# A four-layer graph network on one core: in each attention step the mask product opens the PSUM bank and the score product closes it, and the preparation of the first batch's weights is spread over its tiles

## The chip, the cores and the metric

The kernel runs on one core of a Trainium2 chip. The metric is the device time of one launch in microseconds (us), of which lower is better; the figure for a kernel is the median over several runs. One further execution was recorded by the hardware profiler, and every row quoted here comes from it. A time in a row is counted from the start of that execution's span.

## What is computed

There are 32 graphs (batches) of 512 nodes with 256 features, a dense adjacency `adj` of 512x512 for each, and four residual layers. Each layer normalizes, applies ReLU, and adds its result to `x`:

```
h = relu(layernorm(x)); x = x + L0(h, adj)   # agg = adj @ h + eps*h; 256 -> 1024; RMS norm; SiLU; 1024 -> 256
h = relu(layernorm(x)); x = x + L1(h, adj)   # sigmoid attention, times adj, rows divided by their sum
h = relu(layernorm(x)); x = x + L2(h, adj, adj)
h = relu(layernorm(x)); x = x + L3(h, adj)   # D^-1/2 adj D^-1/2 (h W) + b

def L2(h, edge, adj_mask):                   # 8 heads of 32 features
    q, k, v = split(h @ Wq.T), split(h @ Wk.T), split(h @ Wv.T)
    scores = q @ k.T / sqrt(32) + edge * W_e[head]
    scores = where(adj_mask | eye, scores, -inf)
    return merge(softmax(scores) @ v) @ Wo.T
```

## The kernel before, in words

Each engine has its own hand-written instruction stream, and semaphores are the only order between engines. A batch passes through two halves: the **front** (layers 0 and 1) and the **back** (layers 2 and 3). `phases(t, tf, nx)`, written once for each engine, interleaves the back of batch `t`, the front of batch `tf` and the first steps of batch `nx`. The program is `phases(None, 0, 1)`, which does only the front of batch 0, then `phases(0, 1, 2)`, then a hardware loop of `phases(t, t+1, t+2)` for t from 1 to 29, then two calls that run out.

Inside `phases` a grid of steps `g = -4 ... 31` sets the order. At step g TensorE issues `scores` for attention step `i = g + 4`. There are 32 of these per batch, 8 heads by 4 row tiles: `h, n = divmod(i, 4)`. Each fills one of the two PSUM banks `SB_[i % 2]` (named "score" in the rows) with two products of 128x512. The first (line L1249) is queries by keys in a four-byte format, with weights from `qk_stack`. The second (L1250) is in bf16, with weights from `neg_mask`, and puts a very large value of the head's sign wherever `unlinked` says that there is no edge. VectorE (`bias`, L921) then adds the edge term and takes the row's extreme, ScalarE (`exps`, L606) takes exponentials into `prob`, and TensorE turns `prob` (L1259, bank "turn"). For i >= 2 `scores` waits on the semaphore `biased`, that is, until VectorE has read the bank.

`qk_stack` is filled by 4 small DMAs per head from the SP queue (L280), after VectorE has written the low parts of queries and keys. TensorE waits on their semaphore, `stacked`, at the first row tile of each head, before both products.

In the front, each of the four row tiles n of layer 0 goes through this chain:

- `hidden` (TensorE, 256 to 1024 in two halves c, banks `FB[0]` and `FB[1]`, named "front"),
- `square` (ScalarE, L546, row sums of squares),
- three small steps on GpSimd (L422 to L426),
- `hidden` on VectorE (L801, into `hid`),
- `tanh` (ScalarE, L553) and `silu` (VectorE, L807),
- `turn_hidden` (TensorE, L1119, back into the same bank),
- `hidden_hi` (ScalarE, L510) and `hidden_lo` (VectorE, L705), which split the result into `s_hi` and `s_lo`,
- `down` (TensorE, L1066 to L1068, 1024 to 256, in four quarters).

Tile n starts at step 8n - 4, so the TensorE products of tile n + 1 stand in the queue behind the turns of tile n, and the first quarters of `down` for tile n behind those products.

Every matrix is split once into a high part (ScalarE, `hi`, L510) and a low part (VectorE, `lo`, L705). For W1 this is done before batch 0. For the others it is done within batch 0: ScalarE makes the high parts of W2, WL, W3 and the three projections in one go before the first `square`, and VectorE does all the rest (low parts, the signs and magnitudes of the head weights, eight 128x128 `neg_mask` tiles, the copies of two small shared products) in one go at step g = 3. TensorE waits for the last of it, `SETUP_DVE`, at step g = 6, before the first `down`. GpSimd's first work on batch 0 after its layer norm is `add_b2` (L413), which waits until all weights are loaded.

Of the kernel before, what the change touches and what calls it, by code (L numbers as in the profile page):

```python
# [13 lines left out]
P = 128  # L14
# [15 lines left out]
def gnn_kernel(nc, x, adj, adjT, maskT, W1, b1, rmsw, W2, b2, WL, WLn, bL, WqT, WkT, WvT, WoT, W3, b3, cols, out):  # L30
# [11 lines left out]
    with ExitStack() as ctx:  # L42
# [163 lines left out]
        SETUP_W1, SETUP_DVE = 15, 42  # L206
# [16 lines left out]
        Q1_STEP, K1_STEP = 0, 3  # L223

# [283 lines left out]
        def _(act):  # L508
# [24 lines left out]
            def square(tf, n, c):  # L533
# [12 lines left out]
                act.activation(aside[:, :], FB[c][:, :], ACT.Square, accum_out=ss[:, n, c:c + 1]).then_inc(squared, 1)  # L546
# [8 lines left out]
            def hidden_hi(tf, n, c):  # L555
# [6 lines left out]
                hi(s_hi[:, 4 * c:4 * c + 4, :].rearrange("p f n -> p (f n)"), FB[c][:, :]).then_inc(s_hi_ready, 1)  # L562
# [58 lines left out]
            def phases(t, tf, nx):  # L621
# [10 lines left out]
                for g in GRID:  # L632
                    if f:
# [48 lines left out]
            act.wait_ge(w_loaded, N_W)  # L682
            hi(w2_hi[:, :, :], region[:, 2048:4096].rearrange("p (k n) -> p k n", k=FT)).then_inc(setup_act, 1)
            hi(wl_hi[:, :, :], wl_stage).then_inc(setup_act, 1)
            hi(w3_hi[:, :, :], w3_stage).then_inc(setup_act, 1)
            hi(wp_hi[:, :, :, :], wp_raw[:, :, :, :]).then_inc(setup_act, 1)
            phases(None, 0, 1)
# [8 lines left out]
        def _(dve):  # L696
# [28 lines left out]
            def prepare_rest():  # L725

                dve.wait_ge(setup_act, 5)
                done(lo(w2_lo[:, :, :], region[:, 2048:4096].rearrange("p (k n) -> p k n", k=FT), w2_hi[:, :, :]))
                done(lo(wl_lo[:, :, :], wl_stage, wl_hi[:, :, :]))
                done(lo(w3_lo[:, :, :], w3_stage, w3_hi[:, :, :]))  # L730
                done(lo(wp_lo[:, :, :, :], wp_raw[:, :, :, :], wp_hi[:, :, :, :]))
                for w, sgn, mag in ((cst[:, 8:16], t8, t8b), (cst[:, 6:8], t2, t2b)):
# [6 lines left out]
                done(dve.reciprocal(q_scale, t2c))  # L739
                for h in range(H):  # L740
                    done(dve.tensor_scalar(neg_mask[:, h, :], ident[:, :], t8[:, h:h + 1], -BIG, ALU.mult, ALU.mult))
                dve.wait_ge(setup_pe, 1)
                for c in range(2):
                    done(dve.tensor_copy(wa[:, c, :], SB_[c][:, 0:D]))
# [48 lines left out]
            def hidden(tf, n):  # L793
# [5 lines left out]
                for c in range(2):  # L799
                    cs = slice(N * c, N * c + N)  # L800
                    dve.scalar_tensor_tensor(out=hid[:, cs], in0=FB[c][:, :], scalar=rms[:, n:n + 1], in1=rmsw_b[:, cs],  # L801
# [8 lines left out]
            def hidden_lo(tf, n, c):  # L810
                dve.wait_ge(s_hi_ready, at(tf, 8, 2 * n + c + 1))
                f = slice(4 * c, 4 * c + 4)
                lo(s_lo[:, f, :].rearrange("p f n -> p (f n)"), FB[c][:, :],
# [158 lines left out]
            def phases(t, tf, nx, prepare=None):  # L972
# [5 lines left out]
                for g in GRID:  # L978
# [14 lines left out]
                    if prepare is not None and g == 3:  # L993
                        prepare()
# [68 lines left out]
        def _(pe):  # L1063
# [259 lines left out]
            def phases(t, tf, nx, shared=None):  # L1323
# [62 lines left out]
                if f:  # L1386
                    turn(tf)
# [57 lines left out]
```

## Time and profile before

| | |
|---|---|
| median of 3 runs | 3686.64 us (3686.24 to 3687.06) |
| the profiled execution's own time | 3683.56 us |
| its span, first to last instruction | 3681.6 us |
| mean granted TensorE clock over the span | 0.992 of full speed |
| busy share: TensorE products, weight loads, VectorE, ScalarE, GpSimd | 96%, 68%, 72%, 62%, 21% |

The busy share of TensorE is an average over a first stretch of 113 us in which only the front of batch 0 runs, 31 nearly equal stretches of 112 us, and a last one of some 94 us with only the back of batch 31. Products are pipelined: a row's duration is its latency, and the distance from one start to the next tells what a product costs in a stream.

### The profile page before, as it was taken

How to read it: one execution, taken by the hardware profiler on the slowest of the kernel's cores; microseconds unless marked ns; L12 is line 12 of the kernel's file. 1: busy time of each engine (PE TensorE's matmuls, PEld its weight loads, DVE VectorE, ACT ScalarE, POOL GpSimd, SP SyncE). 2: the span in 40 equal slices, each digit the busy share in tenths (PEclk: the TensorE clock that was granted, in tenths of full speed). 3: DMA queues.
4: the chain of work that ended last, by engine and by line, in shares of the span. 5: the costliest groups of instructions: out<-in, count | busy, mean ns of one | idle time of the engine just before them, and what ended most of it. 6: DMA issues, size and time to landing. Idle time of an engine off the chain costs nothing.

```text
span 3681.6 us, 68425 instructions
## 1 busy us (share of the span) xinstructions
PE 3536.5 (96%) x19886; PEld 2496.9 (68%) x20108; DVE 2646.7 (72%) x6474; ACT 2288.2 (62%) x5062; POOL 772.0 (21%) x1611
## 2 busy tenths in 40 slices
PE   6999999999999999999999999999999999999997
PEld 4666667666677666676666776666776666766664
DVE  5777777777777777777777777777777777777764
ACT  3666566665676665666656766656666656666564
POOL 1122221222221222212222212222112222122210
PEclk8999999999999999999999999999999999999999
DMA  2232222232232332232322323322323222223212
GB/s 88 58 92 79 70 76 73 70 92 69 69 86 52 92 85 70 68 80 63 92 69 70 85 56 87 89 72 63 90 53 92 76 70 78 70 73 92 69 53 63
DMA packets 166940, 275.09 MB, mean 75 GB/s; under 512 B 23908, under 2 KB 59876, under 8 KB 166760
## 3 DMA queue, kind: packets, MB, share of 16 engines
q1 hardware_dynamic: 166760, 273.45, 27.9%
q14 instruction: 160, 1.31, 0.1%
q8 instruction: 20, 0.33, 0.0%
HBM read 122.37 MB, written 16.78 MB: 38 GB/s over the span
## 4 chain that ended last, share of the span: by engine, by line
PE 52%; issue 14%; DVE 14%; ACT 9%; POOL 6%; DMA 2%; SPq 2%; POOLq 0%; DVEq 0%; ACTq 0%; another core or an unknown queue 0%
PE turn L1259 8%; PE value L1274 7%; PE front L1066 6%; PE score L1249 5%; PE front L1067 5%; PE front L1068 5%; PE score L1250 3%; PE front L1096 3%; ACT pT L615 3%; POOL small L398 3%; DVE pT L845 3%; POOL x_out L464 2%; DMA qk_stack<-qk 2%; ACT prob L606 2%; PE front L1108 2%
## 5 line engine op out<-in xcount | busy, mean ns | idle before, releaser
L606 ACT ACTIVATE prob<-prob,small 128x512 f32<-128x512 f32 x1024 | 736.0, 719 | 398.8 <-DVE small L921 397.1
L921 DVE CUSTOM_DVE_ANT_0 prob<-score,adj_sb,drv 128x512 f32<-128x512 f32 x1024 | 760.0, 747 | 150.3 <-PE score L1250 89.0
L1259 PE MATMUL turn<-ident,prob 128*128 128x128 f32 x4096 | 614.9, 275 | 15.3 <-ACT pT L615 8.2
L1259 PEld LDWEIGHTS turn<-ident,prob 128*128 128x128 f32 x4096 | 485.2, 141 | 114.7 <-issue 27.9
L615 ACT ACTIVATE pT<-turn 128x512 f32<-128x512 f32 x768 | 447.3, 585 | 112.3 <-PE turn L1259 112.2
L1249 PE MATMUL score<-qk_stack 128*128 128x512 f32 x1024 | 493.6, 486 | 24.4 <-DMA qk_stack<-qk 12.3
L1066 PE MATMUL front<-w_hi,s_hi 128*128 128x256 f32 x1024 | 356.2, 348 | 12.1 <-DVE drv L746 7.3
L1250 PE MATMUL score<-unlinked,neg_mask 128*128 128x512 bf16 x802 | 313.3, 391 | 0.0
L705 DVE TENSOR_TENSOR s_lo<-front,s_hi 128x512 fp32r<-128x512 f32 x320 | 219.5, 686 | 129.1 <-ACT s_hi L510 129.1
L1067 PE MATMUL front<-w_lo,s_hi 128*128 128x256 f32 x1024 | 289.6, 283 | 0.0
L1068 PE MATMUL front<-w_hi,s_lo 128*128 128x256 f32 x1024 | 289.0, 282 | 0.0
L1066 PEld LDWEIGHTS front<-w_hi,s_hi 128*128 128x128 f32 x1024 | 197.7, 193 | 96.1 <-issue 62.2
L445 POOL TENSOR_TENSOR inv_x<-small,drv 128x128 f32<-128x128 f32 x256 | 94.7, 401 | 792.5 <-DVE small L937 792.5
L1274 PE MATMUL value<-pT,vals 128*32 128x512 f32 x2048 | 253.0, 600 | 5.2 <-issue 5.2
L1096 PE MATMUL front<-adjT_f,hid 128*128 128x512 f32 x512 | 234.5, 602 | 13.6 <-DVE adjT_f L782 11.4
L1300 PE MATMUL score<-prob,hb 128*128 128x512 f32 x512 | 234.7, 602 | 9.9 <-ACT hb L517 9.8
L801 DVE SCALAR_TENSOR_TENSOR hid<-front,small,rmsw_b 128x512 f32<-128x512 f32 x256 | 180.2, 746 | 86.3 <-POOL small L426 86.2
L422 POOL TENSOR_TENSOR small<-small 128x1 f32<-128x1 f32 x128 | 24.8, 194 | 1027.9 <-ACT aside L546 1027.9
L510 ACT ACTIVATE s_hi<-front 128x512 fp32r<-128x512 f32 x320 | 187.6, 586 | 74.4 <-PE front L1154 67.2
L930 DVE COPY pT<-turn 128x512 f32<-128x512 f32 x256 | 176.1, 688 | 74.8 <-PE turn L1259 73.0
L807 DVE SCALAR_TENSOR_TENSOR hid<-aside,hid 128x512 f32<-128x512 f32 x256 | 176.8, 691 | 73.1 <-ACT aside L553 73.0
L1249 PEld LDWEIGHTS score<-qk_stack 128*128 128x128 f32 x1024 | 194.9, 190 | 50.1 <-DVE small L921 27.2
(182 smaller groups left out, 7787.6 us busy)
## 6 DMA issues: line engine op xcount, KB each, us to landing
qk_stack<-qk SPq DMA_DIRECT2D x1024, 128.0 KB, 2.4
adjT_f<-in_adjT SPq DMA_DIRECT2D x32, 1024.0 KB, 5.3
adj_sb<-in_adj SPq DMA_DIRECT2D x32, 1024.0 KB, 7.4
prob<-in_adjT SPq DMA_DIRECT2D x32, 1024.0 KB, 5.3
x_new<-in_x SPq DMA_DIRECT2D x32, 512.0 KB, 4.0
out<-x_out SPq DMA_DIRECT2D x32, 512.0 KB, 3.0
pT<-in_W SPq DMA_DIRECT2D x2, 1024.0 KB, 11.4
rmsw_b<-in_rmsw SPq DMA_DIRECT2D x1, 512.0 KB
```

The source lines that it names most:

```text
L606: act.activation(prob[:, i % 8, :], prob[:, i % 8, :], ACT.Exp, bias=nmax[:, h, n:n + 1], scale=-1.0, accum_out=prsum[:, h, n:n + 1]).then ...
L615: act.activation(pT[:, h % HG, j, :], TB[k % 2][:, :], ACT.Copy).then_inc(pT_act, 1)
L921: dve.tensor_tensor_reduce(out=prob[:, i % 8, :], in0=SB_[i % 2][:, :], in1=adj_sb[:, n, :], scale=neg_w[:, h:h + 1], scalar=3e38, op0=ALU ...
L1066: pe.matmul(ps, a[0], b[0], start=start, stop=False)
L1067: pe.matmul(ps, a[0], b[1], start=False, stop=False)
L1068: return pe.matmul(ps, a[1], b[0], start=False, stop=stop)
L1096: last = pe.matmul(FB[d][:, :], h0[:, m, tile(d)], adjT_f[:, m, :], start=(m == 0), stop=(m == NT - 1))
L1249: pe.matmul(SB_[i % 2][:, :], qk_stack[:, h % 4, 0, tile(n)], qk_stack[:, h % 4, 1, :], start=True, stop=False)
L1250: pe.matmul(SB_[i % 2][:, :], neg_mask[:, h, :], unlinked[:, n, :], start=False, stop=True).then_inc(sc_ps, 1)
L1259: last = pe.transpose(TB[k % 2][:, tile(n)], prob[:, (4 * h + n) % 8, tile(j)], ident[:, :])
L1274: last = pe.matmul(VB[HD * h:HD * h + HD, :], vals[:, j, P * g + HD * h:P * g + HD * h + HD], pT[:, h, j, :], start=(j == 0), stop=(j == N ...
L1300: last = pe.matmul(SB_[d][:, :], hb[:, m, tile(d)], adjT_b[:, m, :], start=(m == 0), stop=(m == NT - 1))
```

## The change

Two things are edited.

In `scores` the bf16 mask product now comes first and opens the bank, and the score product closes it and signals VectorE. The waits for the bank, for `unlinked` and for the low parts stand ahead of the mask product; the wait for `stacked` stands between the two.

In batch 0 the preparation is cut into pieces that stand at chosen steps. ScalarE: W2 at g = 2, the other high parts at g = 10. VectorE: signs at g = -4, the low part of W2 at g = 3, the other low parts at g = 11, `neg_mask` at g = 19, the shared copies at g = 27. TensorE waits at g = 6 only for the low part of W2 (`SETUP_W2`), and for the rest before the turn of the back half. For batch 0 alone the odd tiles use the two "score" banks in place of the "front" banks, so `hidden` of tile n waits for the split of tile n - 2 and not of tile n - 1; the shared products move to the "turn" banks.

```diff
-        SETUP_W1, SETUP_DVE = 15, 42
+        SETUP_W1, SETUP_W2, SETUP_DVE = 15, 27, 42
...
+        def hidden_bank(tf, n, c):
+
+            return (SB_ if isinstance(tf, int) and tf == 0 and n % 2 else FB)[c]
...
+            def prepare_w2():
+
+                act.wait_ge(w_loaded, N_W)
+                hi(w2_hi[:, :, :], region[:, 2048:4096].rearrange("p (k n) -> p k n", k=FT)).then_inc(setup_act, 1)
+
+            def prepare_rest():
+                hi(wl_hi[:, :, :], wl_stage).then_inc(setup_act, 1)
+                hi(w3_hi[:, :, :], w3_stage).then_inc(setup_act, 1)
+                hi(wp_hi[:, :, :, :], wp_raw[:, :, :, :]).then_inc(setup_act, 1)
...
-            phases(None, 0, 1)
+            phases(None, 0, 1, {2: prepare_w2, 10: prepare_rest})
...
-            phases(None, 0, 1, prepare_rest)
+            phases(None, 0, 1, {-4: prepare_signs, 3: prepare_w2, 11: prepare_low, 19: prepare_masks, 27: prepare_shared})
...
             def hidden(tf, n, c):
-                if n:
+                if isinstance(tf, int) and tf == 0:
+                    if n > 1:
+                        pe.wait_ge(s_hi_ready, at(tf, 8, 2 * n + c - 3))
+                        pe.wait_ge(s_lo_ready, at(tf, 8, 2 * n + c - 3))
+                elif n:
 
                     pe.wait_ge(s_hi_ready, at(tf, 8, 2 * n + c - 1))
                     pe.wait_ge(s_lo_ready, at(tf, 8, 2 * n + c - 1))
...
             def scores(t, i):
                 h, n = divmod(i, NT)
-                if n == 0:
-                    pe.wait_ge(stacked[h % 4], at(t, 128, 64 * (h // 4 + 1)))
                 if i == 0:
                     pe.wait_ge(unlinked_ready, at(t, 1, 1))
 
                     pe.wait_ge(qk_lo_ready, at(t, 4, 2))
                 if i >= 2:
                     pe.wait_ge(biased, at(t, 32, i - 1))
-                pe.matmul(SB_[i % 2][:, :], qk_stack[:, h % 4, 0, tile(n)], qk_stack[:, h % 4, 1, :], start=True, stop=False)
-                pe.matmul(SB_[i % 2][:, :], neg_mask[:, h, :], unlinked[:, n, :],
+                pe.matmul(SB_[i % 2][:, :], neg_mask[:, h, :], unlinked[:, n, :], start=True, stop=False)
+                if n == 0:
+                    pe.wait_ge(stacked[h % 4], at(t, 128, 64 * (h // 4 + 1)))
+                pe.matmul(SB_[i % 2][:, :], qk_stack[:, h % 4, 0, tile(n)], qk_stack[:, h % 4, 1, :],
                           start=False, stop=True).then_inc(sc_ps, 1)
...
                     if shared is not None and g == 6:
-                        pe.wait_ge(setup_dve, SETUP_DVE)
+                        pe.wait_ge(setup_dve, SETUP_W2)
...
+                if shared is not None:
+                    pe.wait_ge(setup_dve, SETUP_DVE)
                 if f:
                     turn(tf)
```

On TensorE, at the start of a batch's attention in the loop (the first two attention steps, behind a product for the values), there stands before:

```order
L1068 MATMUL value<-wp_hi,bT_lo 128x256
L1242 ISA
L1246 REGISTER_ALU [waits unlinked_ready,stacked0]
L1249 MATMUL score<-qk_stack 128x512 [waits qk_lo_ready]
L1250 MATMUL score<-unlinked,neg_mask 128x512
L1249 MATMUL score<-qk_stack 128x512
L1250 MATMUL score<-unlinked,neg_mask 128x512
L1066 MATMUL value<-wp_hi,bT_hi 128x256
```

and now:

```order
L1090 MATMUL value<-wp_hi,bT_lo 128x256
L1270 REGISTER_ALU [waits unlinked_ready]
L1273 MATMUL score<-unlinked,neg_mask 128x512 [waits qk_lo_ready]
L1275 ISA
L1276 MATMUL score<-qk_stack 128x512 [waits stacked0]
L1273 MATMUL score<-unlinked,neg_mask 128x512
L1276 MATMUL score<-qk_stack 128x512
L1088 MATMUL value<-wp_hi,bT_hi 128x256
```

The wait for the stacking DMAs has moved from before both products to between them; the number of instructions is the same.

On VectorE, in batch 0 from the first tile's `s_lo` on, there stands before:

```order
L705 TENSOR_TENSOR s_lo<-front,s_hi 128x512 x2
L705 TENSOR_TENSOR w_lo<-pT,w_hi 128x2048
L705 TENSOR_TENSOR wl_lo<-pT,wl_hi 128x512
L705 TENSOR_TENSOR w_lo<-pT,w_hi 128x512
L705 TENSOR_TENSOR wp_lo<-wp_raw,wp_hi 128x1536
L733 TENSOR_SCALAR drv<-cst 128x8
```

After these come ten more small ones on `drv` (signs and magnitudes), the eight on `neg_mask`, four copies and sums of the shared products, and only then the second tile's `hid` (L801). Now there stands:

```order
L716 TENSOR_TENSOR s_lo<-front,s_hi 128x512 x2
L716 TENSOR_TENSOR w_lo<-pT,w_hi 128x2048
L823 SCALAR_TENSOR_TENSOR hid<-score,small,rmsw_b 128x512 x2
L829 SCALAR_TENSOR_TENSOR hid<-aside,hid 128x512 x2
L716 TENSOR_TENSOR s_lo<-score,s_hi 128x512 x2
L842 TENSOR_TENSOR x_in<-front,x_in 128x256
L777 BN_STATS small<-x_in 128x6
L716 TENSOR_TENSOR wl_lo<-pT,wl_hi 128x512
L716 TENSOR_TENSOR w_lo<-pT,w_hi 128x512
L716 TENSOR_TENSOR wp_lo<-wp_raw,wp_hi 128x1536
L823 SCALAR_TENSOR_TENSOR hid<-front,small,rmsw_b 128x512 x2
```

Of the preparation only the low part of W2 is left between the first tile's split and the second tile's `hid`; the three other low parts stand one tile later.

On ScalarE, in batch 0 from the last T_hi to the second tile's squares, before:

```order
L510 ACTIVATE T_hi<-front 128x512 x2
L510 ACTIVATE w_hi<-pT 128x2048
L510 ACTIVATE wl_hi<-pT 128x512
L510 ACTIVATE w_hi<-pT 128x512
L510 ACTIVATE wp_hi<-wp_raw 128x1536
L546 ACTIVATE aside,small<-front 128x512 x2
L553 ACTIVATE aside<-hid 128x512 x2
L510 ACTIVATE s_hi<-front 128x512 x2
```

and now:

```order
L514 ACTIVATE T_hi<-front 128x512 x2
L550 ACTIVATE aside,small<-front 128x512 x2
L557 ACTIVATE aside<-hid 128x512 x2
L514 ACTIVATE w_hi<-pT 128x2048
L514 ACTIVATE s_hi<-front 128x512 x2
L550 ACTIVATE aside,small<-score 128x512 x2
L557 ACTIVATE aside<-hid 128x512 x2
L514 ACTIVATE wl_hi<-pT 128x512
L514 ACTIVATE w_hi<-pT 128x512
L514 ACTIVATE wp_hi<-wp_raw 128x1536
L514 ACTIVATE s_hi<-score 128x512 x2
```

The four high parts no longer stand before the first squares; one stands before the first tile's split, three before the second tile's.

## Rows read from the trace of the kernel before

**Rows 1.** Waits of TensorE over nine batches, 1455 to 2463 us: total, times, longest.

```profile
PE score L1249 <- DMA qk_stack<-qk: 2.8, 9, 0.6
```

**Rows 2.** Timeline of TensorE, one batch's first attention steps: start, us, engine, line, operation.

```profile
1579.62 0.95 PE L1249 MATMUL score<-qk_stack 128*128 128x512 f32 x2 [0.26 <-DMA qk_stack<-qk]
...
1581.36 0.49 PE L1249 MATMUL score<-qk_stack 128*128 128x512 f32 x1
1581.70 0.39 PE L1250 MATMUL score<-unlinked,neg_mask 128*128 128x512 bf16 x1
...
1583.10 0.49 PE L1249 MATMUL score<-qk_stack 128*128 128x512 f32 x1 [0.34 <-DVE small L921]
```

**Rows 3.** Timeline of TensorE in the dense part of the same batch.

```profile
1596.26 0.60 PE L1259 MATMUL turn<-ident,prob 128*128 128x128 f32 x4
1596.62 0.48 PE L1249 MATMUL score<-qk_stack 128*128 128x512 f32 x1
1596.94 0.39 PE L1250 MATMUL score<-unlinked,neg_mask 128*128 128x512 bf16 x1
1597.16 0.60 PE L1259 MATMUL turn<-ident,prob 128*128 128x128 f32 x4
```

**Rows 4.** Timeline of TensorE's weight loads at the same place.

```profile
1596.59 0.19 PEld L1249 LDWEIGHTS score<-qk_stack 128*128 128x128 f32 x1
1596.93 0.10 PEld L1250 LDWEIGHTS score<-unlinked,neg_mask 128*128 128x128 bf16 x1 [0.15 <-issue]
1596.95 0.58 PEld L1259 LDWEIGHTS turn<-ident,prob 128*128 128x128 f32 x4
```

**Rows 5.** Timeline of TensorE in batch 0.

```profile
24.97 1.89 PE L1080 MATMUL score<-pT,cst 128*128 128x256 f32 x8
...
33.17 1.12 PE L1119 MATMUL front<-ident,hid 128*128 128x128 f32 x4 [5.98 <-DVE hid L807]
...
35.79 0.76 PE L1108 MATMUL front<-b_rows,ones_rows 128*128 128x512 f32 x1
...
48.81 0.58 PE L1066 MATMUL front<-w_hi,s_hi 128*128 128x256 f32 x1 [7.34 <-DVE drv L746]
```

**Rows 6.** Timeline of VectorE in batch 0.

```profile
30.98 1.41 DVE L801 SCALAR_TENSOR_TENSOR hid<-front,small,rmsw_b 128x512 f32<-128x512 f32 x2 [8.17 <-POOL small L426]
...
37.01 2.28 DVE L705 TENSOR_TENSOR w_lo<-pT,w_hi 128x2048 fp32r<-128x2048 f32 x1
...
40.78 1.76 DVE L705 TENSOR_TENSOR wp_lo<-wp_raw,wp_hi 128x1536 fp32r<-128x1536 f32 x1
...
44.80 2.53 DVE L741 TENSOR_SCALAR neg_mask<-ident,drv 128x128 bf16<-128x128 f32 x8
...
48.79 1.41 DVE L801 SCALAR_TENSOR_TENSOR hid<-front,small,rmsw_b 128x512 f32<-128x512 f32 x2
...
60.79 1.41 DVE L801 SCALAR_TENSOR_TENSOR hid<-front,small,rmsw_b 128x512 f32<-128x512 f32 x2 [3.40 <-POOL small L426]
...
71.85 1.41 DVE L801 SCALAR_TENSOR_TENSOR hid<-front,small,rmsw_b 128x512 f32<-128x512 f32 x2 [4.17 <-POOL small L426]
...
80.29 0.42 DVE L820 TENSOR_TENSOR x_in<-front,x_in 128x256 f32<-128x256 f32 x1 [1.42 <-PE front L1068]
```

**Rows 7.** Timeline of ScalarE in batch 0.

```profile
24.02 1.91 ACT L510 ACTIVATE w_hi<-pT 128x2048 fp32r<-128x2048 f32 x1 [2.27 <-DMA wo<-in_WoT]
...
28.25 0.57 ACT L546 ACTIVATE aside<-front 128x512 f32<-128x512 f32 x1
```

**Rows 8.** Timeline of GpSimd in batch 0.

```profile
24.07 2.80 POOL L413 TENSOR_TENSOR x_in<-x_new,b_b 128x256 f32<-128x256 f32 x4 [15.95 <-DMA wo<-in_WoT]
29.84 0.19 POOL L422 TENSOR_TENSOR small<-small 128x1 f32<-128x1 f32 x1 [2.98 <-ACT aside L546]
...
42.27 0.32 POOL L422 TENSOR_TENSOR small<-small 128x1 f32<-128x1 f32 x1 [11.33 <-ACT aside L546]
```

**Rows 9.** Busy time by engine in a stretch of batch 0, with the granted clock.

```profile
40.00:80.00 40.00, 28.47 (x153) 25.44 (x152) 22.55 (x50) 10.81 (x22) 2.92 (x9) 0.78 0.00 1
```

More of the change, by code:

```diff
@@ L723, in prepare_w1, with prepare_w2, prepare_low @@
                 assert step[0] == SETUP_W1, step[0]
-            def prepare_rest():
+            def prepare_w2():
+                dve.wait_ge(setup_act, 2)
+                done(lo(w2_lo[:, :, :], region[:, 2048:4096].rearrange("p (k n) -> p k n", k=FT), w2_hi[:, :, :]))
+                assert step[0] == SETUP_W2, step[0]
+            def prepare_low():
                 dve.wait_ge(setup_act, 5)
-                done(lo(w2_lo[:, :, :], region[:, 2048:4096].rearrange("p (k n) -> p k n", k=FT), w2_hi[:, :, :]))
                 done(lo(wl_lo[:, :, :], wl_stage, wl_hi[:, :, :]))
@@ L739, in prepare_rest, with prepare_masks, prepare_shared @@
                 done(dve.reciprocal(q_scale, t2c))
+            def prepare_masks():
                 for h in range(H):
                     done(dve.tensor_scalar(neg_mask[:, h, :], ident[:, :], t8[:, h:h + 1], -BIG, ALU.mult, ALU.mult))
+            def prepare_shared():
                 dve.wait_ge(setup_pe, 1)
                 for c in range(2):
-                    done(dve.tensor_copy(wa[:, c, :], SB_[c][:, 0:D]))
+                    done(dve.tensor_copy(wa[:, c, :], TB[c][:, 0:D]))
                 done(dve.tensor_copy(t2, VB[:, 0:2]))
@@ L800, in hidden @@
                     cs = slice(N * c, N * c + N)
-                    dve.scalar_tensor_tensor(out=hid[:, cs], in0=FB[c][:, :], scalar=rms[:, n:n + 1], in1=rmsw_b[:, cs],
+                    dve.scalar_tensor_tensor(out=hid[:, cs], in0=hidden_bank(tf, n, c)[:, :], scalar=rms[:, n:n + 1], in1=rmsw_b[:, cs],
                                              op0=ALU.mult, op1=ALU.mult).then_inc(hid_ready, 1)
@@ L992, in phases @@
                                 stats(tf, 1, f_norm, norm_tiles(0), x_in, n)
-                    if prepare is not None and g == 3:
-                        prepare()
+                    if g in prepare:
+                        prepare[g]()
                     if b and g >= 0 and g % 4 == DVE_TURN:
@@ L1107, in hidden @@
                     pe.wait_ge(T_lo_ready, at(tf, 2, c + 1))
-                pe.matmul(FB[c][:, :], ones_rows[:, c, :], b1_rows[:, :], start=True, stop=False)
+                pe.matmul(hidden_bank(tf, n, c)[:, :], ones_rows[:, c, :], b1_rows[:, :], start=True, stop=False)
                 for k in range(DT):
@@ L1111, in hidden @@
                         pe.wait_ge(T_lo_ready, at(tf, 2, k + 1))
-                    last = product(FB[c][:, :], (T_hi[:, k, tile(n)], T_lo[:, k, tile(n)]),
+                    last = product(hidden_bank(tf, n, c)[:, :], (T_hi[:, k, tile(n)], T_lo[:, k, tile(n)]),
                                    (w1_hi[:, k, cs], w1_lo[:, k, cs]), False, k == DT - 1)
@@ L1118, in turn_hidden @@
                 for f in range(4):
-                    last = pe.transpose(FB[c][:, tile(f)], hid[:, tile(4 * c + f)], ident[:, :])
+                    last = pe.transpose(hidden_bank(tf, n, c)[:, tile(f)], hid[:, tile(4 * c + f)], ident[:, :])
                 last.then_inc(f_turned, 1)
```

20 lines of the change are left out of this document (9 added, 11 removed).

## The prediction

> **What bounds the kernel now.** I read the busy shares first: TensorE stands at 96%, so a gain must come from what TensorE waits for, not from another engine's work. Then the waits of TensorE over nine batches of the loop. They are few and short; the one that this change is aimed at is the score product's wait for the stacking DMAs, 2.8 us in nine waits, 0.31 us once a batch [rows 1]. The timeline shows where it falls: at the first attention step of a batch, 0.26 us of idle TensorE in the batch shown [rows 2]. The reader is to see that both products of that step stand behind the wait, though the mask product needs nothing that the DMA brings.
>
> The other place is batch 0, where only one half runs and nothing covers a wait. TensorE waits 5.98 us for the first tile's `silu` and 7.34 us for the end of VectorE's preparation [rows 5]. The granted clock between 40 and 80 us is 0.78 of full speed [rows 9], that is, a mixture of the two levels.
>
> **The score pair in the loop.** First, what a product costs in a stream. Two score products with one mask product between them take 0.95 us where a score alone takes 0.49 [rows 2], so a pair costs 0.46 and a product 0.23. In the dense part a cycle of four transposes, score and mask is 0.90 long [rows 3]: 0.46 for the pair leaves 0.44, or 0.11 for a transpose.
>
> *The DMA wait.* The mask product can now run inside it. A wait of 0.31 us holds its 0.23, so the end of the pair moves 0.23 earlier. What hangs on it: `bias` of step 0, which is free at that time, then steps 2, 3 and 4, which wait for `bias`. The waits behind (0.34 at step 4 [rows 2]) hang on the same chain and move with it, so I carry the gain to the end of the batch: 31 batches by 0.23 = 7.1 us. The ends are 0, if a later wait swallows it, and 0.31 by 31 = 9.6.
>
> *The first load after a wait for VectorE.* Steps 2 and 4 start when VectorE has released the bank. There score start to mask start is 0.34 [rows 2], 0.11 more than the stream's 0.23: the load of `qk_stack`, 0.19 long, is partly bare. Now the mask's load stands there, 0.10 long [rows 4], so up to 0.09 is saved at each. The two are in series (`bias` of step 2 releases step 4): 0 to 0.18 per batch. I take the middle, 0.09, since step 2 starts as the product before it ends and may have had its load covered: 31 by 0.09 = 2.8 us.
>
> *In the stream.* 27 of a batch's 32 pairs follow transposes. The score's load starts with the last transpose, and its product follows; the mask's load is not brought forward but stands at 1596.93, after 0.15 of idle, 0.01 before its product at 1596.94. The load of the next transpose starts at 1596.95, 0.21 before its product, so a four-byte load is hidden behind a running mask product [rows 3, 4]. In the new order the mask's short load stands behind the last transpose and the score's behind the mask, where the transpose's load stands today. I count this edit at nothing. What hides it is the 0.23 of the mask's own stream against a load of 0.19. The bounds are what the rows resolve, 0.01 either way: 0.01 by 32 by 31 = 10 us of loss or gain.
>
> **Batch 0, tile by tile.** The gain is followed on `hid` of each tile [rows 6].
>
> *Tile 0.* ScalarE's squares stand behind 28.25 - 24.02 = 4.23 us of high parts [rows 7]. Without those, the squares could start when TensorE has finished the second half of `hidden`, just before 24.97 [rows 5]; they take 29.84 - 28.25 = 1.6 us for two, most of the first before that. GpSimd is then the later one: its add of `b2` ends at 24.07 + 2.80 = 26.87 [rows 8]. The norm steps start there in place of 29.84, and `hid` at 28.0 in place of 30.98: 2.9 us earlier. The signs, from 40.78 + 1.76 = 42.54 to 44.80, so 2.3 us, move in front of it and lie in VectorE's idle 8.17 us, of which 5.2 remain [rows 6].
>
> *Tile 1.* The same chain brings TensorE's `hidden` from 35.79 to about 32.8 [rows 5] and the norm steps from 42.27 to 39.3 [rows 8]. ScalarE's 1.9 us for W2 [rows 7] now delay the split of tile 0, but `hidden` of tile 1 no longer waits for that split (the other two banks), and `down` of tile 0 stands behind it on TensorE. The norm steps take 30.98 - 29.84 = 1.1, so `hid` of tile 1 is ready at 40.5. VectorE has by then the low part of W2 behind it (2.28 long, from 34.7 on). So `hid` starts at 40.5 in place of 48.79: 8.3 earlier. The 7.34 us wait on TensorE goes.
>
> *Tile 2.* In the old trace `down` of tile 0 starts with `hid` of tile 1 (48.81 and 48.79) and holds up the turns; now it is done before. That makes tile 2 ready some 2 us sooner after `hid` than the 60.79 - 48.79 = 12.0 of before, at 50.0. But what is late next is VectorE. ScalarE's other high parts (4.23 - 1.9 = 2.3) stand in front of tile 1's split, and then come three low parts, from 37.01 + 2.28 = 39.29 to 42.54, 3.25 us, where VectorE had 3.40 idle [rows 6]. With a split that is late by 1.6 it is free at 51.8 only. `hid` of tile 2: 51.8 in place of 60.79, 9.0 earlier.
>
> *Tile 3 and the end.* The masks' 2.53 lie in the idle 4.17 before the fourth `hid`; the shared copies, from 47.33 to 48.79, 1.46, lie in the 1.42 before 80.29 [rows 6]. Both at nothing (0.04). The loads of `x`, `adjT` and `adj` for the next batches hang on the same semaphores and move along. So batch 0 ends 9.0 us earlier. Bounds: 2.9, if only tile 0's part comes through, and 12 (below).
>
> *The clock.* Four transposes took 1.12 at 33.17, behind 5.98 of idle, and 0.60 in the dense part [rows 3, 5]: the low level. The new gap there is still about 3 us, so I keep the low level for tile 1. TensorE's 28.47 us of busy time at 0.78 [rows 9] would be 22.2 at full clock, 6.3 less, of which half may lie on the path: 3 us more gain, the upper bound of 12. In the Trainium skill, "TensorE: Matmul & The Clock Gate", Part 1 ("What's actually happening"), the throttled state is the default and activity releases it; by that rule fewer gaps bring the full level sooner and the sum would be 21.9 in place of 18.9. The row with 0.78 is from a stretch with waits of 7.34 and less, and says only that gaps of this size go with the low level.
>
> **Sum.** 9.0 + 7.1 + 2.8 = 18.9 us, against the profiled execution's 3683.56: 3664.7. That execution lies 3.1 below the median of the runs, 3686.64, so the forecast for the median is 3667.7, rounded 3668.
>
> **Rivals.**
>
> *Slower: the score's load does not hide behind the mask product.* If TensorE can't bring a four-byte load forward over a bf16 product, the 0.11 that is bare after a wait would be bare in every pair: 32 by 32 by 0.11 = 113 us, so 3686.6 - 18.9 + 113 = 3781. It decides from 0.019 a pair on (18.9 over 1,024). For it: the mask's load today is not brought forward over the score. Against: the transpose's load is, over the mask [rows 4]. Chance 0.06.
>
> *The loop's gain is swallowed*, and only batch 0 counts: 3686.6 - 9.0 = 3677.6. For it: three more waits for VectorE follow within 10 us of each batch's start, and a stream cost of 0.01 a pair would do the same. Against: they are fed by the step that moves. Chance 0.13.
>
> *Batch 0 gives only tile 0's 2.9*, because the moved pieces take the place of the waits removed (the three low parts in a gap of 3.40, the high parts in front of a split): 3686.6 - 2.9 - 9.9 = 3673.8. For it: that gap is nearly full. Against: the 7.34 us that TensorE waited are not needed by anything. Chance 0.09.
>
> *Batch 0 runs at full clock*: 3664.7. Chance 0.10.
>
> **How the numbers follow.** The forecast keeps 0.62, with a range of its own of 3660 to 3676 (the bounds of the loads, 0 to 0.18 a batch, and most of the 0.01 a pair). All cases but the slower one lie between 3664 and 3678; widened by the stream's bounds this gives 3659 to 3680. About 0.2%, 7.4 us, is what a measurement of this kernel can tell from no change, so faster means below 3679.3. Of the swallowed case a third may end within 0.2%, and some of the third rival with a loss in the stream: same 0.08. Slower 0.06, faster 0.86.
>
> **What would show it.** In the loop: the score product still starts when the DMA lands, but a mask product now runs before it; the distance between batches falls from 112.0 by 0.2 to 0.4 us; the cycle of four transposes, mask and score stays at 0.90. If that cycle is 0.92 or more, the stream's step is wrong. In batch 0: GpSimd's first norm step at 27, `hid` at 28, 40.5, 52 and 63, VectorE busy without a gap before the third; the score banks' first use near 105 in place of 113. If the second `hid` is later than 42, or the third later than 54, the tile steps are wrong. If the distance between batches does not move, the case of the swallowed gain holds.

## The result and the profile after

The changed kernel takes 3654.97 us (median of 4 runs, 3653.95 to 3658.6) where the kernel before takes 3686.44 beside it: ratio 0.992, 95% interval 0.9907 to 0.9932. The gain of 31.5 us lies outside the forecast's range: the direction was right, the size too small. The profiled execution took 3655.88, span 3654.1, 27.5 less than the span before.

First the waits of TensorE over nine batches of the loop (total, times, longest), as in [rows 1]:

```profile
PE front L1145 <- DVE hid L829: 3.9, 9, 0.4
PE score L1273 <- DVE small L943: 3.1, 9, 0.3
...
PE score L1276 <- DMA qk_stack<-qk: 2.2, 9, 0.5
```

The wait for the stacking DMAs is still there, 0.24 a batch in place of 0.31. TensorE's timeline at a batch's start, which answers to [rows 2], and its weight loads there:

```profile
1563.82 0.28 PE L1090 MATMUL value<-wp_hi,bT_lo 128*128 128x256 f32 x1
1564.29 0.50 PE L1276 MATMUL score<-qk_stack 128*128 128x512 f32 x1 [0.19 <-DMA qk_stack<-qk]
1564.63 0.39 PE L1273 MATMUL score<-unlinked,neg_mask 128*128 128x512 bf16 x1
1564.67 0.58 PE L1276 MATMUL score<-qk_stack 128*128 128x512 f32 x1
1565.09 0.28 PE L1088 MATMUL value<-wp_hi,bT_hi 128*128 128x256 f32 x1
...
1567.44 0.39 PE L1273 MATMUL score<-unlinked,neg_mask 128*128 128x512 bf16 x1 [0.34 <-DVE small L943]
1567.48 0.58 PE L1276 MATMUL score<-qk_stack 128*128 128x512 f32 x1
```

```profile
1563.93 0.10 PEld L1273 LDWEIGHTS score<-unlinked,neg_mask 128*128 128x128 bf16 x1
1564.28 0.19 PEld L1276 LDWEIGHTS score<-qk_stack 128*128 128x128 f32 x1 [0.25 <-DMA qk_stack<-qk]
```

The first mask's load (its product is one of the missing records) stands at 1563.93, ahead of the wait; the score's load stands where the DMA lands. Behind VectorE's wait the score now starts 0.04 after the mask (1567.44, 1567.48); before, mask started 0.34 after score. The difference of 0.30 is not the gain, since a start alone does not tell what a product costs: the second `value` product behind the pair starts 0.74 after the pair's start here (1568.18) and 0.80 before (1583.10 to 1583.90).

The dense part, products and then loads, for [rows 3] and [rows 4]:

```profile
1580.55 0.60 PE L1285 MATMUL turn<-ident,prob 128*128 128x128 f32 x4
1580.98 0.38 PE L1273 MATMUL score<-unlinked,neg_mask 128*128 128x512 bf16 x1
1581.01 0.58 PE L1276 MATMUL score<-qk_stack 128*128 128x512 f32 x1
1581.44 0.60 PE L1285 MATMUL turn<-ident,prob 128*128 128x128 f32 x4
```

```profile
1580.32 0.59 PEld L1285 LDWEIGHTS turn<-ident,prob 128*128 128x128 f32 x4
1580.88 0.10 PEld L1273 LDWEIGHTS score<-unlinked,neg_mask 128*128 128x128 bf16 x1
1580.99 0.19 PEld L1276 LDWEIGHTS score<-qk_stack 128*128 128x128 f32 x1
1581.20 0.48 PEld L1285 LDWEIGHTS turn<-ident,prob 128*128 128x128 f32 x3
```

The cycle is 0.89 where it was 0.90, and the 0.15 of idle ahead of the mask's load is gone. Over all such cycles between 336 and 3460 us the mean is 0.887 (161 cycles) against 0.903 before (157), 0.016 less.

Batch 0: TensorE's waits, VectorE's four `hid`, GpSimd's first norm step of each tile, and the busy time by engine from 40 to 80 us with the granted clock, for [rows 5], [rows 6], [rows 8] and [rows 9]:

```profile
30.07 1.12 PE L1145 MATMUL front<-ident,hid 128*128 128x128 f32 x4 [3.34 <-DVE hid L829]
41.81 0.66 PE L1145 MATMUL score<-ident,hid 128*128 128x128 f32 x4 [2.06 <-DVE hid L829]
53.84 1.11 PE L1145 MATMUL front<-ident,hid 128*128 128x128 f32 x4 [3.02 <-DVE hid L829]
```

```profile
27.87 1.41 DVE L823 SCALAR_TENSOR_TENSOR hid<-front,small,rmsw_b 128x512 f32<-128x512 f32 x2 [3.00 <-POOL small L430]
39.62 1.41 DVE L823 SCALAR_TENSOR_TENSOR hid<-score,small,rmsw_b 128x512 f32<-128x512 f32 x2 [3.08 <-issue]
48.84 1.76 DVE L716 TENSOR_TENSOR wp_lo<-wp_raw,wp_hi 128x1536 fp32r<-128x1536 f32 x1
51.65 1.41 DVE L823 SCALAR_TENSOR_TENSOR hid<-front,small,rmsw_b 128x512 f32<-128x512 f32 x2 [1.04 <-POOL small L430]
62.37 1.41 DVE L823 SCALAR_TENSOR_TENSOR hid<-score,small,rmsw_b 128x512 f32<-128x512 f32 x2 [0.78 <-POOL small L430]
```

```profile
26.66 0.19 POOL L426 TENSOR_TENSOR small<-small 128x1 f32<-128x1 f32 x1
38.42 0.19 POOL L426 TENSOR_TENSOR small<-small 128x1 f32<-128x1 f32 x1 [10.66 <-ACT aside L550]
49.49 1.16 POOL L426 TENSOR_TENSOR small<-small 128x1 f32<-128x1 f32 x1 [9.97 <-ACT aside L550]
```

```profile
40.00:80.00 40.00, 25.85 (x136) 21.44 (x137) 27.32 (x65) 18.39 (x34) 5.29 (x11) 0.84 0.00 1
```

The 7.34 us wait is gone, and the four `hid` stand within 0.9 of the forecast 28, 40.5, 51.8 and 63.

**Where the loop's gain arises.** The distance between batches is exact to some hundredths, so the loop can be read as a ledger. For each kernel I took the start of some products, counted from the batch's first query-key projection product, averaged over 27 batches between 336 and 3460 us (values that a missing record shifts by over 0.8 left out), and subtracted the mean of the kernel before. Minus is earlier; us per batch. `value` and `down` are TensorE's products of these names, and `e1` to `e11` are the experiments of the next section:

```
product at (us in kernel before)      changed  e1     e2     e3     e4     e5     e6     e10    e11    e8
value behind steps 0, 1    (10.59)    -0.30  -0.32  +0.01  -0.12  +0.08   0.00  -0.31  -0.51  -0.30  -0.28
value behind step 4        (13.26)    -0.45  -0.48  +0.02  -0.28  +0.08  +0.01  -0.31  -0.45  -0.29  -0.44
value, fourth group        (20.07)    -0.39  -0.40  +0.02  -0.22  +0.08  +0.01  -0.31  -0.39  -0.29  -0.01
last product of `down`     (72.14)    -0.66  -0.65  +0.02  -0.48  -0.17  +0.01  -0.27  -0.64  -0.55  -0.28
next batch's first        (112.09)    -0.62  -0.62  +0.04  -0.47  -0.15  +0.07  -0.23  -0.57  -0.54  -0.26
```

The column of the changed kernel reads: 0.30 at steps 0 and 1; 0.15 more at steps 2 and 4, of which 0.06 is given back soon after; then 0.26 over the some 25 pairs behind, 0.010 a pair; 0.04 given back at the end. Followed from product to product, each pair of the 25 brings 0.016, as in the dense cycle. That would be 0.40; 0.06 of it is given back at a turn of `hid` some 31 us into the batch, and the rest in smaller amounts from 63 us on.

### The profile page after: what moved, and what is told of

Its sections match the earlier page's. It is cut to its first block, busy times and chain, and to the rows that moved or that the text cites. A ratio compares the mean times of both kernels' runs of the same rounds, so it can differ in the third digit from the quotient of the medians.

```text
span 3654.1 us, 68375 instructions
## 1 busy us (share of the span) xinstructions
PE 3516.6 (96%) x19886; PEld 2543.3 (70%) x20108; DVE 2640.3 (72%) x6474; ACT 2286.3 (63%) x5062; POOL 772.9 (21%) x1611
## 4 chain that ended last, share of the span: by engine, by line
PE 50%; issue 14%; DVE 14%; ACT 9%; POOL 6%; DMA 2%; SPq 2%; DVEq 0%; POOLq 0%; ACTq 0%
PE turn L1285 8%; PE value L1300 7%; PE score L1276 6%; PE front L1088 5%; PE front L1089 5%; PE front L1090 5%; PE score L1273 3%; PE front L1118 3%; ACT pT L619 3%; POOL small L402 3%; DVE pT L867 3%; DVE prob L943 2%; DMA qk_stack<-qk 2%; ACT prob L610 2%; POOL x_out L468 2%
## 5 line engine op out<-in xcount | busy, mean ns | idle before, releaser
L1276 PE MATMUL score<-qk_stack 128*128 128x512 f32 x1024 | 593.0, 583 | 10.7 <-DMA qk_stack<-qk 10.7
L1273 PE MATMUL score<-unlinked,neg_mask 128*128 128x512 bf16 x802 | 306.4, 382 | 13.6 <-DVE small L943 11.9
L1088 PE MATMUL front<-w_hi,s_hi 128*128 128x256 f32 x1024 | 303.3, 296 | 5.5 <-DVE s_lo L716 5.5
L1180 PE MATMUL front<-pT,hf 128*128 128x512 f32 x512 | 227.8, 598 | 2.0 <-DVE pT L867 2.0
```

Source lines behind the costliest of these rows:

```text
L1088: pe.matmul(ps, a[0], b[0], start=start, stop=False)
L1273: pe.matmul(SB_[i % 2][:, :], neg_mask[:, h, :], unlinked[:, n, :], start=True, stop=False)
L1276: pe.matmul(SB_[i % 2][:, :], qk_stack[:, h % 4, 0, tile(n)], qk_stack[:, h % 4, 1, :], start=False, stop=True).then_inc(sc_ps, 1)
```

## The experiments

**The two edits apart.** `e1` is the kernel before with the edit of `scores` alone; `e2` is the changed kernel with `scores` put back:

```diff
-                pe.matmul(SB_[i % 2][:, :], neg_mask[:, h, :], unlinked[:, n, :], start=True, stop=False)
-                if n == 0:
-                    pe.wait_ge(stacked[h % 4], at(t, 128, 64 * (h // 4 + 1)))
-                pe.matmul(SB_[i % 2][:, :], qk_stack[:, h % 4, 0, tile(n)], qk_stack[:, h % 4, 1, :],
+                pe.matmul(SB_[i % 2][:, :], qk_stack[:, h % 4, 0, tile(n)], qk_stack[:, h % 4, 1, :], start=True, stop=False)
+                pe.matmul(SB_[i % 2][:, :], neg_mask[:, h, :], unlinked[:, n, :],
```

> The kernel before with the two products of each attention step swapped and nothing else; batch 0 prepares as before. My theory now: the loop's gain is about 0.53 us for each of 31 batches (0.29 from the DMA wait, 0.15 from the shorter load behind a wait for VectorE, 0.30 from the stream, 0.1 to 0.2 given back), plus 2 us in the last batch, so 17 to 21 us below the kernel before, with the first attention step of the first batch where it stood before (113 us). Rival, the prediction's own sum: 0.32 a batch, 9.9 us, the remainder of the gain coming from batch 0 or from the clock, and the cycle of four transposes and a pair at 0.90.

> The changed kernel with the old order of the two products (score first, mask second, wait for the stacking DMAs ahead of both); the preparation is spread. My theory: batch 0 alone gives 8 to 10 us (9.2 in the two profiles), and the distance between batches is that of the kernel before, about 112.0 us. Rival: the two edits hang together (the spread shifts loads and stores of later batches), so that the distance between batches falls by over 0.1 us with the old order as well, and the gain is over 12 us.

Beside a kernel before of 3684.25, `e1` took 3664.16 (ratio 0.9947, 0.9931 to 0.9964) and `e2` 3674.65 (0.9976, 0.9966 to 0.9985): 20.1 and 9.6 us. Together that is 29.7, against 31.5 for the changed kernel and 28.8 when it ran again (`e12`, below), so the edits add. `e1` has the changed kernel's column to within 0.03, `e2` that of the kernel before to within 0.04. The prediction's 9.9 for the loop falls here, its 9.0 for batch 0 stands.

**The start of a batch.** `e3` puts the wait for `stacked` ahead of both products; `e10` puts the masks of steps 0 and 1 ahead of it; `e11` has the old order in steps 2 and 4. Their core lines:

```diff
+                if n == 0:
+                    pe.wait_ge(stacked[h % 4], at(t, 128, 64 * (h // 4 + 1)))
...
-                if n == 0:
-                    pe.wait_ge(stacked[h % 4], at(t, 128, 64 * (h // 4 + 1)))
```

```diff
-                pe.matmul(SB_[i % 2][:, :], neg_mask[:, h, :], unlinked[:, n, :], start=True, stop=False)
+                for m in ((0, 1) if i == 0 else () if i == 1 else (i,)):
+                    pe.matmul(SB_[m % 2][:, :], neg_mask[:, h, :], unlinked[:, m % NT, :], start=True, stop=False)
```

```diff
+                old = i in (2, 4)
+                if not old:
+                    pe.matmul(*mask, start=True, stop=False)
...
+                last = pe.matmul(*score, start=old, stop=not old)
+                if old:
+                    last = pe.matmul(*mask, start=False, stop=True)
```

> The changed kernel with the wait for the stacking DMAs put back ahead of both products; the mask product still opens the bank. My theory: only the filling of the DMA wait is lost, 0.23 to 0.29 us a batch, 7 to 9 us over the changed kernel, and the cycle of the dense part stays at 0.885. Rival: the wait is swallowed by the later waits for VectorE, and the time rises by less than 3 us; or the whole loop gain hangs on it, and the time rises by 15 us or more.

> The changed kernel with the mask products of attention steps 0 and 1 both ahead of the first wait for the stacking DMAs. My theory: 0.24 us a batch of that wait is left in the changed kernel, and a second mask product of 0.23 fits into it, so 0.1 to 0.23 us a batch, 3 to 7 us below the changed kernel (distance between batches 111.25 to 111.35). Rival: the later waits for VectorE swallow it, since the second pair's score is no longer followed by anything sooner: within 1.5 us of the changed kernel.

> The changed kernel with the old order of the pair in attention steps 2 and 4 of each batch alone, the two that start when VectorE releases the bank. My theory: each start costs the four-byte load that stands bare after the wait, 0.10 us more than the mask's, and the two are in series: 0.2 us a batch, 6 us over the changed kernel. Rival (the prediction's middle value): 0.09 a batch, 2.8 us; or nothing, if the load of queries and keys is brought forward there.

`e3` took 3661.4 (0.9939, 0.9923 to 0.9956), 22.9 us below the kernel before beside it. Its column ends 0.15 above the changed kernel's, 4.7 us over 31 batches, under the 7 to 9 that I had expected; by the times, each beside its own kernel before, it lies 5.9 (`e12`) to 8.6 us above. Filling the wait is worth less than the mask's 0.23, because the wait ahead of both products leaves only the mask's short load behind it: `e3` still gains 0.12 at steps 0 and 1.

`e10` took 3653.7 (0.9921, 0.9904 to 0.9937), as the changed kernel does, so the rival held. Its ledger says why: 0.51 earlier behind step 1, back at 0.45 behind step 4. The DMA's landing now sets the first score, VectorE's read of it releases step 2, and that chain waits all the same. The first attention steps there:

```profile
1560.13 0.73 PE L1277 MATMUL score<-qk_stack 128*128 128x512 f32 x2
...
1563.29 0.39 PE L1274 MATMUL score<-unlinked,neg_mask 128*128 128x512 bf16 x1 [0.34 <-DVE small L943]
```

`e11` took 3657.29 (0.993, 0.9913 to 0.9946). Its column parts from the changed kernel's by 0.17 at steps 2 and 4, but the 0.06 is then not given back, and at the end 0.08 is lost: 2.5 us. That is the rival, the prediction's 0.09, and not my 0.2. The bare load itself can be seen (step 4, score first, for 1567.44 and 1567.48 above):

```profile
1567.46 0.50 PE L1280 MATMUL score<-qk_stack 128*128 128x512 f32 x1 [0.46 <-DVE small L943]
1567.80 0.39 PE L1282 MATMUL score<-unlinked,neg_mask 128*128 128x512 bf16 x1
```

**The stream.** `e4` keeps the old order in steps 0 to 4 and has the new one from step 5 on (`first = i >= 5` chooses). `e5` and `e6` replace the bf16 mask product by a stand-in of four-byte format and equal shape, in the old order and in the new (here `e6`); both leave the mask out of the scores:

```diff
-                pe.matmul(SB_[i % 2][:, :], neg_mask[:, h, :], unlinked[:, n, :], start=True, stop=False)
+                pe.matmul(SB_[i % 2][:, :], ones_rows[:, 0, :], b1_rows[:, :], start=True, stop=False)
```

> The changed kernel with the old order (wait, score, mask) in attention steps 0 to 4 of a batch and the new order in steps 5 to 31. My theory: the DMA wait's part and the shorter load's part are lost (0.44 us a batch, about 13.6 us over the changed kernel), and the stream's 0.30 a batch remains: cycle 0.885, drift of 0.012 a pair. Rival, the prediction's step (the stream gives nothing): 17 us or more over the changed kernel, all of the loop's gain being at the start of a batch.

> The changed kernel with the mask product replaced by a product of the same shape in the four-byte format (a row of ones by the bias row of W1), as the second of the pair and with the wait for the stacking DMAs ahead of both, the old order; the mask is left out of the scores. My theory (the gain in the loop comes from which load stands bare: about 0.11 us for a four-byte load after a wait, about 0.01 for a bf16 load): distance between batches like that of the kernel before, 112.0 us, a little less if the 0.01 of the mask's load in each pair falls away. Rival (the order of the two products in itself, whatever their format): 112.0 here as well; the run after this one tells them apart.

> The same four-byte stand-in for the mask product (which is left out of the scores), now as the first of the pair, with the wait for the stacking DMAs between the two, the new order. My theory of the loads: only the filling of the DMA wait is gained over the old order with the same stand-in, 0.1 to 0.25 us a batch (3 to 8 us over the launch), since a four-byte load is bare after each wait for VectorE in either order. Rival (the order in itself): the full 0.6 us a batch, 18 us or more.

`e4` took 3669.54 (0.9958, 0.9941 to 0.9974), 14.7 below the kernel before beside it; its four runs lie far apart, 3666.41 to 3673.01. Its column falls by 0.25 between the fourth value group and the end of `down`, as the changed kernel's does (0.26): the stream's gain is real and does not need the start. Of it 0.08 is lost again at steps 0 and 1, where `e4` waits longer for the same DMAs, 0.41 a batch in place of 0.31:

```profile
PE score L1280 <- DMA qk_stack<-qk: 3.7, 9, 0.6
```

At the end `e4` keeps 0.15, so it loses 0.47 a batch, 14.6 us, to the changed kernel: nearer to my 13.6 than to the rival's 17. The times alone, 14.1 to 16.8 us apart, would not decide between the two; the column does. So part of a gain in the stream was lost at a wait that grew.

`e5` took 3674.82 (0.9977, 0.9968 to 0.9987) and `e6` 3666.96 (0.9953, 0.9937 to 0.997). In `e6` the new order gains 0.31 at steps 0 and 1, nothing at steps 2 and 4, and loses 0.04 in the dense part. Its end lies 0.30 before that of `e5`, near the bound of what I expected of the loads (0.25) and half of what the order in itself should give (0.6). The dense cycle in `e5` and then in `e6`:

```profile
1586.44 0.60 PE L1285 MATMUL turn<-ident,prob 128*128 128x128 f32 x4
1586.80 0.48 PE L1275 MATMUL score<-qk_stack 128*128 128x512 f32 x1
1587.11 0.39 PE L1276 MATMUL score<-b_rows,ones_rows 128*128 128x512 f32 x1
1587.34 0.60 PE L1285 MATMUL turn<-ident,prob 128*128 128x128 f32 x4
```

```profile
1586.35 0.60 PE L1285 MATMUL turn<-ident,prob 128*128 128x128 f32 x4
1586.71 0.48 PE L1273 MATMUL score<-b_rows,ones_rows 128*128 128x512 f32 x1
1587.03 0.40 PE L1276 MATMUL score<-qk_stack 128*128 128x512 f32 x1
```

Their mean cycle is 0.905 and 0.906 (158 cycles each), against 0.903 for bf16 second and 0.887 for bf16 first. So neither the order nor the bf16 format alone shortens a cycle. What does is seen in the weight loads. These are the loads in `e5`:

```profile
1586.77 0.19 PEld L1275 LDWEIGHTS score<-qk_stack 128*128 128x128 f32 x1
1586.88 0.19 PEld L1276 LDWEIGHTS score<-b_rows,ones_rows 128*128 128x128 f32 x1
1587.12 0.59 PEld L1285 LDWEIGHTS turn<-ident,prob 128*128 128x128 f32 x4
```

A load that is brought forward starts with the product ahead of its own (in the changed kernel the score's load at 1580.99, the mask product at 1580.98). The distance from its start to that of the next such load is then what the product ahead of its own costs. The mean distance from each load's start to the next load's, over 168 cycles of each kernel between 336 and 3460 us:

```
from the load of        last       first of   second of  next
                        transpose  the pair   the pair   transpose  cycle
before (score, mask)    0.109      0.344      0.016      0.216      0.903
changed (mask, score)   0.109      0.109      0.216      0.235      0.887
e5 (score, stand-in)    0.109      0.110      0.236      0.233      0.905
e6 (stand-in, score)    0.109      0.110      0.237      0.232      0.905
```

(The cycle holds 0.218 more, for two transposes.) A mask product costs 0.216 in either place, a four-byte product 0.232 to 0.237. The first load of the pair starts 0.109 or 0.110 ahead of the second one's wherever both are brought forward, so a four-byte load directly behind the transposes costs no more than 0.001 over a bf16 one. The old order alone has the 0.016: there the mask's load is not brought forward over the score (0.344 is a transpose's 0.109 and the score's 0.235), and it stands bare between the two products for 0.016 in each cycle. That is the whole difference between 0.903 and 0.887. `e2`, which has the old order too, shows the same 0.016. In `e5` and `e6` no load is held back, so the order changes nothing, and their cycle is the longer one because the stand-in costs some 0.02 more than the mask. Why the mask's load is brought forward over the transposes and not over the score is not shown.

**Batch 0.** `e7` uses the front banks for all tiles, `e8` makes ScalarE's and VectorE's preparation in one go each, `e9` puts ScalarE's pieces back before the first squares; `e12` is the changed kernel again, as their measure. The core lines of the first three:

```diff
-            return (SB_ if isinstance(tf, int) and tf == 0 and n % 2 else FB)[c]
+            return FB[c]
```

```diff
-            phases(None, 0, 1, {-4: prepare_signs, 3: prepare_w2, 11: prepare_low, 19: prepare_masks, 27: prepare_shared})
+            phases(None, 0, 1, {3: prepare_all})
```

```diff
-            phases(None, 0, 1, {2: prepare_w2, 10: prepare_rest})
+            prepare_w2()
+            prepare_rest()
+            phases(None, 0, 1)
```

> The changed kernel with the front banks alone in batch 0, so that each tile's first product waits for the split of the tile before it (as in the kernel before); the preparation stays spread. My theory: in the changed kernel the products of tiles 1 to 3 run some 2 to 3 us ahead of that split, so each tile's `hid` comes 1 to 3 us later and batch 0 loses 3 to 6 us. Rival: the pieces of preparation were the only thing that batch 0 waited for, and the banks change nothing (within 1.5 us).

> The changed kernel, in batch 0 with ScalarE's high parts all at step 2 and VectorE's preparation all at step 3, in one go, and TensorE waiting at step 6 only for the low part of W2. My theory: VectorE is then busy for 12 us in front of the second tile's `hid`, which moves from 39.6 to about 46 us, and batch 0 loses 5 to 7 us. Rival: the 7.34 us that TensorE waited were a matter of the semaphore's place alone, and the second `hid` is later by under 2 us.

> The changed kernel with ScalarE's four high parts in one go before the first tile's squares, as in the kernel before; VectorE's pieces stay spread. My theory: only the first tile's 2.9 us are lost (the squares behind 4.2 us of high parts, `hid` of the first tile at 30.8 in place of 27.9), and a little of it is won back at the third tile, where ScalarE has less in front of the split: 2 to 3 us over the changed kernel. Rival: the third tile was held up by ScalarE's pieces and all of it is won back, 0 to 1 us.

> The changed kernel itself, once more, beside the three runs before it on the same chip, as their measure: 29 to 32 us below the kernel before, distance between batches 111.47 us.

Beside a kernel before of 3685.15, `e12` took 3656.36 (0.9923, 0.991 to 0.9937), `e7` 3659.34 (0.9932, 0.9919 to 0.9946), `e9` 3657.9 (0.9927, 0.9914 to 0.9941) and `e8` 3674.48 (0.997, 0.996 to 0.9981). `e12` is 28.8 us below, a little less than expected. VectorE's third and fourth `hid` in `e12`, then the third in `e7`, then the first and the fourth in `e9`:

```profile
52.01 1.41 DVE L823 SCALAR_TENSOR_TENSOR hid<-front,small,rmsw_b 128x512 f32<-128x512 f32 x2 [1.05 <-POOL small L430]
62.77 1.41 DVE L823 SCALAR_TENSOR_TENSOR hid<-score,small,rmsw_b 128x512 f32<-128x512 f32 x2 [0.78 <-POOL small L430]
```

```profile
55.22 1.41 DVE L823 SCALAR_TENSOR_TENSOR hid<-front,small,rmsw_b 128x512 f32<-128x512 f32 x2 [2.82 <-POOL small L430]
```

```profile
31.61 1.41 DVE L825 SCALAR_TENSOR_TENSOR hid<-front,small,rmsw_b 128x512 f32<-128x512 f32 x2 [4.66 <-POOL small L430]
...
63.77 1.41 DVE L825 SCALAR_TENSOR_TENSOR hid<-score,small,rmsw_b 128x512 f32<-128x512 f32 x2 [0.78 <-POOL small L430]
```

The second pair of banks is worth 3 us, as expected at the lower end (third `hid` 3.2 later without it). In `e9` the first `hid` is 3.5 later than the 28.14 of `e12`, but the fourth only 1.0, and the time 1.5, which is within the spread of the runs (3656.71 to 3659.45 against 3655.37 to 3658.67): most of tile 0's 2.9 us is won back, between my theory and the rival. ScalarE has less in front of the later splits there, but the granted clock from 40 to 80 us is also higher in this profile, 0.90 against 0.84, and the two were not separated. In `e8` the second `hid` moves back to where it was before:

```profile
48.53 1.41 DVE L834 SCALAR_TENSOR_TENSOR hid<-score,small,rmsw_b 128x512 f32<-128x512 f32 x2
...
1579.62 0.75 DVE L954 CUSTOM_DVE_ANT_0 prob<-score,adj_sb,drv 128x512 f32<-128x512 f32 x1 [0.26 <-issue]
```

GpSimd's first degree step of batch 0, a mark of its end, stands at 119.48 in place of 112.90: 6.6 us, as expected. The other 11 us are in the loop, which I had not expected: VectorE is idle for 0.27 once in each batch, before its fourth `bias`, with no wait that the profile shows (second line), and the ledger loses 0.38 there. The loop's VectorE code is the same in both kernels, and no other kernel here shows idle time of this kind on VectorE in its loop. Its cause stays open.

## Why the prediction was right or wrong

**The step that failed** is "In the stream: I count this edit at nothing". It measured 0.26 us a batch, 8.1 us over 31 batches, close to the bound of 10 that the prediction had set from the 0.01 that the rows resolve. The reason given for nothing, that a load of 0.19 hides behind the mask's 0.23, was true of the score's load. What it overlooked is the other load of the pair. The prediction had read it, after 0.15 of idle and 0.01 before its product [rows 4], but did not ask what becomes of this 0.01 when the mask goes first. It is the 0.016 of bare load in each cycle of the old order, and it is gone in the new one. The sign that was to show an error, a cycle of 0.92 or more, looked for a loss alone. The opening of the prediction, that a gain must come from what TensorE waits for, was too narrow too: no row of a product shows a wait in that cycle, only the row of the load. The Trainium skill, "TensorE: Matmul & The Clock Gate", "Weight-path perf modes — Fast Weight Load (FWL) and DoubleRow", says that the fast load applies to weights that aren't FP32 and measured about twice as fast; the loads of 0.10 and 0.19 agree.

**The DMA wait**: 0.23 a batch was forecast, 0.30 measured, a miss of 2.2 us. The mechanism was right: from the first score's load to the last `value` product behind step 1 it is 1.62 us before and 1.38 now (means of 27 batches), 0.24 less. The other 0.06 is that this load starts earlier, 8.91 in place of 8.97 after the batch's first projection product, with 0.02 of uncertainty on each; why the DMA lands earlier is not shown. The later waits did not swallow the gain. They would swallow more (`e10`): the landing of the DMA is the bound now.

**The load behind a wait for VectorE**: the middle of 0 to 0.18 was right, by 0.09 in the ledger and 0.08 in `e11`, though by another way: both loads are saved (0.15), and 0.06 is lost soon after. It is lost at the turn of `hid` that stands 15.8 us into the batch (0.47 ahead of it, 0.39 behind it); in the batch read, VectorE's `hid` ends there at 1570.64 and the turn starts at 1570.70.

**Batch 0**: 9.0 forecast, 9.6 measured by `e2`, 9.2 between the two profiles: the back half's first product in a score bank starts at 104.40 in place of 113.61 (forecast: near 105), GpSimd's first degree step at 112.49 in place of 121.69. The nine profiles with the changed code of batch 0 in full have that last step anywhere from 109.57 to 114.83, with a mean of 112.0; the two with the old code have it at 121.69 and 118.98 (`e1`). So batch 0 gives some 8 to 10 us, and a single profile says no more than this. Tile 2's step had the right time and the wrong cause: VectorE was to be the late one, but it waits 1.04 for GpSimd. By the rule that the prediction cites for the clock (the Trainium skill, "TensorE: Matmul & The Clock Gate", Part 1), the sum was to be 21.9; the granted clock from 40 to 80 us is 0.84 after and 0.77 to 0.84 in the others with this code, against 0.78 and, in `e1`, 0.87 with the old one, so no gain of the clock shows here.

**The rest of the miss.** Span for span, the loop gave 16.3 us from the first to the last degree step where 9.9 was forecast (the first two distances grew by 0.9, so it is under 31 times 0.62), batch 0 gave 0.2 more, and the stretch behind the last degree step 2.0, which is not the change's: it lasts 84.2 to 84.8 us in some profiles and 86.4 to 86.7 in others, 84.6 with the old order (`e2`) and 86.4 with the new (`e1`), and the granted clock of its last part is 0.97 in the changed kernel and 0.91 in the kernel before (0.97 in `e2` too, 0.91 in `e1`). 4.0 us more lie between the medians: the profiled execution before stands 2.9 under the median beside the changed kernel, that of after 0.9 over its own, and 0.2 lies between spans and times.

**The rivals**: the slower case and the swallowed gain are refuted by the ledger, "only tile 0's 2.9" by `e2`, and "batch 0 at full clock" by the granted 0.84.

## What to carry to other kernels

In a stream of short products, read the row of the weight loads too: a load that starts behind idle time, just ahead of its own product, is not brought forward and is paid for in each repetition, and 0.01 us a pair is 8 us when there are 800 pairs. Another order of the same products can take it away; a difference at the resolution of a row must be averaged over many cycles before it is called nothing. Split a wait so that it stands only in front of what needs it, and expect that filling it further gives nothing once the awaited transfer itself is the bound. Preparation cut into pieces pays where the pieces lie in waits of their engine, but look also at what they share with other engines.

## What was not expected of the hardware

GpSimd's small norm step took 1.16 us in place of 0.19 at 49.49, and ended at 50.65, when VectorE's `wp_lo`, which ran from 48.84 for 1.76, had ended at 50.60. In `e3` another of these steps, its operation at 46.35, took 2.07 in place of 0.56 and ended at 48.42, behind a `wp_lo` from 46.26 to 48.02:

```profile
46.26 1.76 DVE L716 TENSOR_TENSOR wp_lo<-wp_raw,wp_hi 128x1536 fp32r<-128x1536 f32 x1
46.35 2.07 POOL L430 TENSOR_TENSOR small<-small,drv 128x1 f32<-128x1 f32 x1
```

In the kernel before, too, the step at 42.27 took 0.32 and ended 0.05 behind `wp_lo` [rows 6, 8]. So in these rows a long VectorE operation that reads two SBUF tiles holds GpSimd up until it ends. The Trainium skill, "GPSIMD Engine Reference", "1. Specifications", names the SBUF interfaces as shared with VectorE, with contention for operations of two SBUF inputs; these rows agree and show the size. To move `wp_lo` away from the norm steps could win back about 1 us in batch 0; this was not tried.

The other is the gap of 0.27 us without a wait in `e8`: 11 us over a launch that hang on nothing in the loop's own code.
